# Graph-attention pair steps: destination terms one step sooner, the last tile's chain reordered

### What does this kernel compute?

```python
x = x + deformable_conv(layernorm(x))            # 4 x 128 x 32 x 32
t = tokens(x)                                    # 4096 x 128
n = layernorm(t)
h = (n @ W_gat).reshape(M, HEADS, NUM_EXPERTS)   # 4 heads, 4 experts
a_src, a_dst = (h * att_src).sum(-1), (h * att_dst).sum(-1)
e = leaky_relu(a_src[src] + a_dst[dst], 0.2)     # one per edge and head
alpha = softmax of e over the edges of one dst
agg = segment_sum(h[src] * alpha, dst)
scores = layernorm(agg).mean over heads
w = softmax(top 2 of scores)
out = t + sum over experts of w_e * (gelu(n @ W1[e] + b1[e]) @ W2[e] + b2[e])
```

### Which lines change?

The unit from which the pair steps carry the hidden products becomes 24 instead of 25. `dst_logits(p + 2)` runs inside step p, released by a semaphore at the end of `dst_sums` rather than by the step's logits. The last weighing goes ahead of a `down`, and a `down` behind the last image's transposes. On VectorE the first sort moves a round earlier, the last tile's chain goes ahead of the count and an output, and the picks and the rest's rounds are cut into other pieces. On SyncE the rest is sent ahead of the digits and the last rows behind the first digits. `rest` and `rest_top` get a place in another buffer.

```diff
-        PAIR_UNIT = 25
+        PAIR_UNIT = 24
 # SyncE
-            for b in range(2, B):
-                rows(b)
+            rows(2)
+            sp.wait_ge(picked, 1)
+            for q in range(4):
+                n = PICKED - OWN
+                sp.dma_start(rest[:, q * n:(q + 1) * n], pairs2[32 * q:32 * q + 32, OWN:PICKED]).then_inc(rest_in, 16)
...
             digits_in(0)
+            rows(3)
             digits_in(1)
-            sp.wait_ge(picked, 1)
-            for q in range(4):
-                n = PICKED - OWN
-                sp.dma_start(rest[:, q * n:(q + 1) * n], pairs2[32 * q:32 * q + 32, OWN:PICKED]).then_inc(rest_in, 16)
 # TensorE
+                if m == 3 * NT - 1:
+                    weigh(m)
                 if n >= 1 and f == NF:
                     down(n - 1)
...
-            weigh(3 * NT - 1)
-            down(n0)
...
             turn_tokens(B - 1, 1, 1)
+            down(n0)
             pe.wait_ge(conv_read, NT)
             project(B - 1, 3)
...
-            down(n0 + 1)
             up(n0 + 2, 0)
             up(n0 + 2, 1)
...
                 if p == 0:
                     pe.wait_ge(last_read, 1)
                 else:
-                    pe.wait_ge(pair_lg, p)
+                    pe.wait_ge(dst_read, p)
...
-            down(n0 + 2)
+            down(n0 + 1)
+            dst_logits(0)
             up(n0 + 3, 0)
             up(n0 + 3, 1)
-            dst_logits(0)
+            down(n0 + 2)
+            dst_logits(1)
             down(n0 + 3)
-            up(n0 + 4, 0)
-            up(n0 + 4, 1)
-            down(n0 + 4)
             for p in range(NSUB):
                 n = PAIR_UNIT + p
-                if p < NSUB - 1:
-                    dst_logits(p + 1)
-                if n < UNITS:
-                    up(n, 0)
-                    up(n, 1)
+                up(n, 0)
+                up(n, 1)
                 for e in range(NE):
-                    if e == 3 and n < UNITS:
+                    if e == 2 and p < NSUB - 2:
+                        dst_logits(p + 2)
+                    if e == 3:
                         down(n)
                     add_pairs(p, p % 2, e, last=(p == NSUB - 1))
 # VectorE
+                V.tensor_copy(act_gate[:, 1:2], ident[:, 0:1]).then_inc(dst_read, 1)   # ends dst_sums
...
+                    if j == 2:
+                        turn_keys()
                     if j == 3:
-                        turn_keys()
-                        pick_pairs(pairs2, pairs1[:, :], 0, 8, False)
+                        pick_pairs(pairs2, pairs1[:, :], 0, 24, False)
                     if j == 4:
-                        pick_pairs(pairs2, pairs1[:, :], 8, 24, False)
-                    if j == 5:
-                        pick_pairs(pairs2, pairs1[:, :], 32, OWN - 32, False)
+                        pick_pairs(pairs2, pairs1[:, :], 24, 16, False)
...
+                if m == 3 * NT - 1:
+                    pick_pairs(pairs2, pairs1[:, :], 40, 16, False)
             unpack(0, OWN)
+            residual(NT - 1)
+            token_scale(B - 1)
+            hots(0, 0)
             add_counts(NSEG - 1)
...
-            outputs(n0 - 1)
-            residual(NT - 1)
-            token_scale(B - 1)
-            hots(0, 0)
             token_inverse(B - 1)
...
             token_norm(B - 1, 4)
+            outputs(n0 - 1)
+            pick_pairs(pairs2, pairs1[:, :], OWN, PICKED - OWN, True)
...
+            V.tensor_tensor(lost[:, 0:1], lost[:, 0:1], pairs2[:, PICKED:PICKED + 1], ALU.max).then_inc(picked, 1)
             outputs(n0)
-            pick_pairs(pairs2, pairs1[:, :], OWN, 16, False)
             token_rows(B - 1, 3)
...
-            outputs(n0 + 1)
             turned_digits(0)
-            pick_pairs(pairs2, pairs1[:, :], OWN + 16, PICKED - OWN - 16, True)
...
+            ve.wait_ge(rest_in, 64)
+            pick_pairs(rest_top, rest, 0, 24, False)
             ve.wait_ge(last_done, 1)
...
+            outputs(n0 + 1)
+            turned_digits(1)
+            pick_pairs(rest_top, rest, 24, 24, False)
+            dst_sums(0, 0)
             outputs(n0 + 2)
-            turned_digits(1)
-            ve.wait_ge(rest_in, 64)
-            pick_pairs(rest_top, rest, 0, 40, False)
-            outputs(n0 + 3)
-            ve.wait_ge(amax_done, 1)
-            dst_sums(0, 0)
-            pick_pairs(rest_top, rest, 40, 56, True)
+            hots(1, 1)
+            pick_pairs(rest_top, rest, 48, 48, True)
...
+            ve.wait_ge(amax_done, 1)
             logits(0, 0)
             weighted(0, 0)
             for p in range(NSUB):
                 u = p % 2
                 spreads(p, u, 0)
                 if p < NSUB - 1:
-                    hots(p + 1, 1 - u)
+                    if p > 0:
+                        hots(p + 1, 1 - u)
                     dst_sums(p + 1, 1 - u)
+                if p < NSUB - 2:
+                    turned_digits(p + 2)
                 spreads(p, u, 1)
                 if p < NSUB - 1:
                     logits(p + 1, 1 - u)
-                if PAIR_UNIT + p <= UNITS:
-                    outputs(PAIR_UNIT + p - 1)
                 spreads(p, u, 2)
                 if p < NSUB - 1:
                     weighted(p + 1, 1 - u)
-                if p < NSUB - 2:
-                    turned_digits(p + 2)
-                spreads(p, u, 3)
+                outputs(PAIR_UNIT + p - 1)
                 if p == 0:
                     ve.wait_ge(rest_out, 64)
                     unpack(OWN, PC)
...
+                spreads(p, u, 3)
                 if p == 1:
                     own_logits()
                 if p == 6:
                     own_rows()
+            outputs(UNITS - 1)
```

More of the change, by code:

```diff
@@ L265, in metaformer @@
         at += NT * VAL
[L266 to L269, removed]
+        rest = scratch[0:32, NSC - 4 * (PICKED - OWN) - REST - 8:NSC - REST - 8]
+        rest_top = scratch[0:32, NSC - REST - 8:NSC]
+        assert GROUP + 2 * SUB * GROUPS <= NSC - 4 * (PICKED - OWN) - REST - 8
         dst_part = arena[:, at:at + 4 * NT * HEADS].rearrange("p (c h i) -> p c h i", c=4, i=NT)
@@ L333, in metaformer @@
         pair_in = [sem(f"pair_in{u}") for u in range(GOT)]
-        pair_lg, pair_ex, last_read, bounds_ready = sem("pair_lg"), sem("pair_ex"), sem("last_read"), sem("bounds_ready")
+        pair_lg, pair_ex, last_read, bounds_ready, dst_read = (sem(n) for n in (
+            "pair_lg", "pair_ex", "last_read", "bounds_ready", "dst_read"))
         digits_turned, digits_copied = sem("digits_turned"), sem("digits_copied")
@@ L756, in add_pairs @@
                     mm.then_inc(sums_done if last and col == SUB - 1 else spread_used, 1)
-            down(n0 + 2)
+            down(n0 + 1)
+            dst_logits(0)
             up(n0 + 3, 0)
             up(n0 + 3, 1)
-            dst_logits(0)
+            down(n0 + 2)
+            dst_logits(1)
             down(n0 + 3)
-            up(n0 + 4, 0)
-            up(n0 + 4, 1)
-            down(n0 + 4)
-            assert n0 + 5 == PAIR_UNIT
+            assert n0 + 4 == PAIR_UNIT
             for p in range(NSUB):
                 n = PAIR_UNIT + p
-                if p < NSUB - 1:
-                    dst_logits(p + 1)
-                if n < UNITS:
-                    up(n, 0)
-                    up(n, 1)
+                up(n, 0)
+                up(n, 1)
                 for e in range(NE):
-                    if e == 3 and n < UNITS:
+                    if e == 2 and p < NSUB - 2:
+                        dst_logits(p + 2)
+                    if e == 3:
                         down(n)
@@ L1440, in _ @@
             token_norm(B - 1, 4)
+            outputs(n0 - 1)
+            pick_pairs(pairs2, pairs1[:, :], OWN, PICKED - OWN, True)
+            V.tensor_scalar(lost[:, 0:1], lost[:, 0:1], lost[:, 1:2], None, ALU.max)
+            done(V.tensor_copy(dve_gate[:, 1:2], ident[:, 0:1]))
+            V.tensor_tensor(lost[:, 0:1], lost[:, 0:1], pairs2[:, PICKED:PICKED + 1], ALU.max).then_inc(picked, 1)
             outputs(n0)
-            pick_pairs(pairs2, pairs1[:, :], OWN, 16, False)
             token_rows(B - 1, 3)
@@ L1446, in _ @@
             V.tensor_copy(a_dst_heads[:, :, :], a_dst[:, :, :].rearrange("p i h -> p h i"))
-            outputs(n0 + 1)
             turned_digits(0)
-            pick_pairs(pairs2, pairs1[:, :], OWN + 16, PICKED - OWN - 16, True)
-            V.tensor_scalar(lost[:, 0:1], lost[:, 0:1], lost[:, 1:2], None, ALU.max)
-            done(V.tensor_copy(dve_gate[:, 1:2], ident[:, 0:1]))
-            V.tensor_tensor(lost[:, 0:1], lost[:, 0:1], pairs2[:, PICKED:PICKED + 1], ALU.max).then_inc(picked, 1)
+            ve.wait_ge(rest_in, 64)
+            pick_pairs(rest_top, rest, 0, 24, False)
             ve.wait_ge(last_done, 1)
```

### What does the profiler show before the change?

How to read it: one execution, slowest core, us unless ns; L and a number is a source line. 1 busy time by engine, 2 the same in 40 slices (tenths; PEclk the granted TensorE clock), 3 DMA queues, 4 the chain that set the end, 5 groups by cost and what they waited for, 6 DMA issues and landing times.

```text
span 671.8 us, 11071 instructions
## 1 busy us (share of the span) xinstructions
PE 521.0 (78%) x3723; PEld 455.9 (68%) x3723; DVE 534.6 (80%) x1609; ACT 373.5 (56%) x1018; POOL 424.4 (63%) x433
## 2 busy tenths in 40 slices
PE   5883848557577796989797989879787689999425
PEld 4663738556566686978696979768666578889424
DVE  6879968767787777897777997777747999788897
ACT  5655556546667665777665786676341322233047
POOL 3053687787877877777877878876037777760042
PEclk9986898888898998989999999989886799999959
DMA  7862566666567568567568666667021185110003
GB/s 249 242 191 83 158 181 195 186 179 201 176 198 208 167 185 231 178 202 196 167 192 208 192 197 173 170 209 180 0 51 31 32 12 67 30 10 1 1 11 115
DMA packets 58197, 94.97 MB, mean 141 GB/s; under 512 B 21916, under 2 KB 36892, under 8 KB 58140
## 3 DMA queue, kind: packets, MB, share of 16 engines
q0 software_dynamic: 25600, 76.50, 40.2%
q1 hardware_dynamic: 32540, 17.75, 11.8%
HBM read 87.49 MB, written 6.71 MB: 140 GB/s over the span
## 4 chain that ended last, share of the span: by engine, by line
POOL 43%; DVE 21%; PE 15%; issue 13%; DMA 4%; ACT 2%; SPq 0%; DVEq 0%; ACTq 0%
POOL arena L484 43%; PE bank L754 5%; DVE x_tok L1605 3%; DMA arena<-cells,idx_i 3%; PE bank L579 2%; PE bank L743 2%; PE bank L666 2%; PE bank L599 1%; DVE arena L1286 1%; DVE scratch L1287 1%; PE bank L655 1%; DVE arena L1312 1%; DVE padded L1314 1%; DVE arena L1221 1%; DVE pairs L1221 1%
## 5 line engine op out<-in xcount | busy, mean ns | idle before, releaser
L484 POOL DMA_INDIRECT arena<-cells,idx_i x288 | 326.7, 1134 | 134.0 <-issue 86.2
L882 ACT ACTIVATE arena<-arena,corner_w 128x128 f32<-128x128 f32 x672 | 206.7, 389 | 118.7 <-DMA arena<-cells,idx_i 118.6
L599 PE MATMUL bank<-ident,arena 128*128 128x128 f32 x1152 | 158.6, 292 | 83.7 <-ACT arena L882 69.5
L599 PEld LDWEIGHTS bank<-ident,arena 128*128 128x128 f32 x1152 | 139.3, 150 | 114.4 <-ACT arena L882 92.6
L1111 DVE TENSOR_TENSOR arena<-arena,corner_w 128x640 f32<-128x640 f32 x96 | 79.2, 825 | 73.4 <-DMA arena<-cells,idx_i 72.7
L502 POOL DMA_INDIRECT padded<-src_rows,pk_src x80 | 81.0, 1012 | 28.2 <-issue 23.8
L896 ACT ACTIVATE scratch<-bank,b_sb 128x512 f32<-128x512 f32 x64 | 43.8, 686 | 78.8 <-PE bank L655 78.7
L610 PE MATMUL bank<-dcnw_sb,scratch 128*128 128x128 f32 x576 | 86.7, 290 | 0.0
L610 PEld LDWEIGHTS bank<-dcnw_sb,scratch 128*128 128x128 f32 x576 | 78.8, 207 | 0.0
L666 PE MATMUL bank<-w_sb,scratch 128*128 128x128 f32 x512 | 69.1, 293 | 9.0 <-DVE arena L1153 5.5
L666 PEld LDWEIGHTS bank<-w_sb,scratch 128*128 128x128 f32 x512 | 65.8, 207 | 11.5 <-issue 8.4
(11 more groups left out here) (258 smaller groups left out, 642.9 us busy)
## 6 DMA issues: line engine op xcount, KB each, us to landing
arena<-cells,idx_i POOLq DMA_INDIRECT x288, 3.8
scratch<-in_L_ffn_edge_index_dram SPq DMA_DIRECT2D x32, 128.0 KB, 3.2
padded<-lo_rows SPq DMA_DIRECT2D x8, 320.0 KB, 3.8
chan<-in_x_dram SPq DMA_DIRECT2D x4, 512.0 KB, 5.2
cells<-n_tok SPq DMA_DIRECT2D x4, 512.0 KB, 4.1
out_dram<-chan SPq DMA_DIRECT2D x8, 256.0 KB, 2.0
cells<-n_tok SPq DMA_DIRECT2D x4, 448.0 KB, 4.7
padded<-src_rows,pk_src POOLq DMA_INDIRECT x80, 2.6
```

The source lines that it names most:

```text
L484: nc.gpsimd.indirect_dma_start(cell[:, u, k, :, :].rearrange("p c f -> p (c f)"), None, squares[t // TB], bass.IndirectOffsetOnAxis(ap=idx ...
L599: mm = nc.tensor.matmul(banks[m % 2][:, j * P:(j + 1) * P], cell[:, t % 2, 3 * g + j, c, :], ident[:, :], is_transpose=True, start=(c == 0 ...
L882: ins = nc.scalar.activation(cell[:, u, k, c, :], cell[:, u, k, c, :], ACT.Copy, scale=corner_w[:, t, k, c:c + 1])
```

### What were the times without the change?

| what | value |
|---|---|
| median of 3 runs | 673.26 us |
| profiled execution, its own time | 673.57 us |
| its span | 671.8 us |
| mean granted TensorE clock | 0.909 |
| TensorE, VectorE, ScalarE, GpSimd busy | 521.0, 534.6, 373.5, 424.4 us |
| 475 to 490 us: TensorE, VectorE busy, clock | 10.34, 10.98, 0.89 |
| 490 to 505 us | 12.27, 5.41, 0.89 |
| 505 to 520 us | 11.87, 11.40, 0.66 |
| 520 to 540 us | 13.28, 18.35, 0.83 |
| 540 to 560 us | 16.85, 19.27, 1.00 |
| 560 to 580 us | 19.92, 17.32, 1.00 |
| 580 to 600 us | 20.00, 17.15, 1.00 |
| 600 to 620 us | 20.00, 16.71, 1.00 |
| 620 to 640 us | 9.42, 17.36, 0.89 |

### What was predicted before the run?

TensorE was taken as the floor from near 536 us: 87.7 us of work ends the pairs near 624 instead of 631.1, tail unchanged. That gains about 7 us, giving 666.0 us, range 661.0 to 671.5.

### Did it help?

Run time went up by 0.67%.

The change made the kernel slower: a median of 677.53 us over 41 runs, against 672.44 us over 41 runs of the kernel before. The forecast was 666.0 us, in a range of 661.0 to 671.5. The ratio is 1.0067, with a 95% interval of 1.0049 to 1.0086.

What follows compares the result with a forecast made beforehand.

Steps and rivals of the forecast that it cites:

- they still run 80 at 1.3 us: GpSimd's row gathers for the pair steps: 80 of them, expected to keep their spacing of 1.3 us.
- the last rows are not the floor: End of the pair steps: the last source rows land near 607 us, ahead of the pairs' end near 624.
- The start of the gathers: Row gathers, behind last rows sent after the digits: start at about 499.5 to 500.5 us instead of 497.49.
- The wait it foresaw in the second step: Second pair step: rows land near 528 us, VectorE wants them at 524 to 525, a stall of 3 to 4 us.
- The front: Ahead of the pair steps: last tile's chain first, reciprocal near 481.4, first exponents from 525.08 to about 516, 9 us.
- The floor: Pair steps from near 536 us: TensorE bounds them with 87.7 us of work, ending near 624 against 631.1.
- The way to the other side: Last rows queue behind the 320 KB digit broadcast, gathers 5 us late, 673 us or a little over; slower by over 1%: 0.07.

### Why was the prediction wrong?

**The main cause.** A gain of about 7 us was forecast, to 666.0 us; the kernel took 677.53 us, against 672.44 before. It came out 0.67% slower because a DMA of 7.5 KB in 2-byte elements, with the digit load behind it, all but stops GpSimd's row gathers for 16 to 17 us (64 packets, against 418 in the four microseconds behind it), and the change brought the third pair step's rows under it. In the trace of the changed kernel VectorE waited 9.60 us for them and TensorE 7.70 us behind it. It takes both parts of the change's timing: counted from the last convolution gather, the gathers start 5.2 us later, and the write leaves 4.9 us sooner. With the late digits written contiguously the wait is gone and the kernel takes 0.9986 of the time before (0.9951 to 1.0022); with only SyncE's old order put back 0.9997 (0.9953 to 1.0042); with the write merely held until those rows are in, and the digit load ahead of it, 0.9948 (0.9901 to 0.9995). In these three the stretch from the last convolution gather to the last pair matmul is 161.2 to 161.9 us, in the changed kernel 172.6. The times of these kernels move by half a per cent without a cause that the traces show; the three lie 0.7 to 1.2% below the changed kernel, all to the same side, and in each trace the 9.60 us wait is gone.

**Which step failed.** The prediction said of the row gathers that "they still run 80 at 1.3 us" and that the last rows are not the floor. It took the pace of issue for the pace of landing. The trace of before already showed otherwise: from 541 to 558 us 64 packets of source rows moved, in the next four microseconds 418, and a digit load issued in there took 20.5 us to land. This standstill cost nothing before, because VectorE took up the rows under it at 563.14, just behind those 418 packets. That slack was what the change spent: in the changed kernel the third step's last four gathers took a median of 16.3 us to land, and VectorE waited 9.60 us.

**The start of the gathers** was sized too small: "at about 499.5 to 500.5", measured 504.14, of which 1.45 us is the later end of the convolution. The last rows wait behind four small DMAs whose issue alone takes SyncE 2.51 us, a digit write of 1.52 us and its landing; the prediction named the digits alone. The wait it foresaw in the second step, 3 to 4 us, was met (3.51), in part by luck: the rows came about 4 us later than forecast (532.17 instead of 528), and VectorE also wanted them about 4 us later (528.7 instead of 524 to 525).

**The front** was right in kind: the root no longer waits behind a down-projection, the reciprocal comes at 483.56 (forecast 481.4) and the first exponents at 520.68 (forecast 516), in an execution whose convolution ended 1.45 us later. The digits came at 501.03, not 498.5: their write left SyncE only behind the four DMAs.

**The floor** lacked a term. The prediction took 87.7 us of TensorE work from about 536 us on and no idle time, and ended the pairs 7 us sooner. With SyncE's old order and the contiguous write together, so that no row is waited for, the work was as forecast (87.8 us from 535.6 us to the end of the pairs), but the stretch is 3.7 us shorter than before, not 7: TensorE stood idle 3.5 us between 540 and 560 us, where VectorE was busy 19.42 of 20 us. Leaving a whole hidden unit, 3.3 to 3.9 us of matmuls, out of the last step of that kernel brought about 1 us, for TensorE then waited for VectorE. In time, the kernel with both edits is not told apart from the one before (1.0001, 0.9958 to 1.0044).

**The way to the other side** that the prediction named, rows queued behind the digit load and gathers 5 us late, was half of the cause, but not "every step waits": two steps did, and the long wait came from a transfer that the prediction did not mention.

**What stays open:** why the write with the load behind it holds the gathers for 16 to 17 us while the write alone stopped them for about 5; why the contiguous write on the kernel before measured 1.0052 (1.0010 to 1.0093) with a stretch within 0.55 us; and why the 3.7 us of shorter stretch don't show in the time of the kernel with both edits. The mark itself, the last convolution gather, lies at 461.98 and 466.24 us in the two traces with the old order and between 461.55 and 467.69 us in the six with the new one, so one trace of each can't tell whether the change costs or gains something ahead of it.

### What carries over to other kernels?

Before work is pulled forward or a transfer is put back, look for stretches of the old trace in which a queue stands still without anyone waiting: they are priced by slack, and a shift of a few microseconds on either side turns them into waits. Read a gather by its packets per microsecond and its landing, not by the spacing of its issues. When two engines are both within a few per cent of a stage's length, what one of them would save is bounded by the other, and the sum needs both.

### What did the runs show of the hardware?

A write of 3,840 elements of 2 bytes, 7.5 KB in all, landed about 8.5 us behind its issue in the kernel before and 10 us in the kernel after, by SyncE's waits for it, and 15.8 us where it went out alone and the gathers moved beside it. A 320 KB load issued right behind it took 20.5 and 19.6 us to land, against 3.8 us behind a contiguous write of the same bytes. While the two were under way GpSimd's gathers moved 64 packets in 16 to 17 us; with the write alone they moved none from 537 to 542 us and 354 in the 12 us behind that. Four DMAs of 6 KB each cost SyncE 2.51 us to issue, more than one of them takes to land (2.0 us).
